# Ternary feed-forward weights kept as int8 in HBM, with loads that convert them

### Which function is being tuned?

```python
def _weight_quant(w):
    scale = 1.0 / jnp.clip(jnp.mean(jnp.abs(w)), 1e-05)
    wq = jnp.clip(jnp.round(w * scale), -1.0, 1.0) / scale
    ...
def _act_quant(x):
    scale = 127.0 / jnp.clip(jnp.max(jnp.abs(x), axis=-1, keepdims=True), 1e-05)
    xq = jnp.clip(jnp.round(x * scale), -128.0, 127.0) / scale
    ...
def _bitlinear(x, w):
    return jnp.einsum('bsi,oi->bso', _act_quant(x), _weight_quant(w))
gate = jax.nn.silu(_bitlinear(x, w_gate))     # w_gate, w_up: 4096 x 1024
up = _bitlinear(x, w_up)
return _bitlinear(gate * up, w_down)          # w_down: 1024 x 4096
...
x = x + _layernorm(attn(_layernorm(x)))       # x: 16 x 2048 x 1024
x = x + _layernorm(ffn(_layernorm(x)))
```

### What was edited?

The scratch tensors s_wg, s_wu and s_wd hold int8 in place of bf16. The staging buffer of the preparation is viewed as int8, with 1024 bytes a partition for a store in place of 2048. The loads of the feed-forward stage write bf16 buffers from int8 tensors, so the transfer converts. They move from SyncE's list to GpSimd's, and to its queue. Everything else stays, the stores to s_t, of which GpSimd issues each after its chunk, among it.

```diff
-    s_wg = dtn("s_wg", [INNER, D], BF16, "Internal")
-    s_wu = dtn("s_wu", [INNER, D], BF16, "Internal")
-    s_wd = dtn("s_wd", [INNER, D], BF16, "Internal")
+    s_wg = dtn("s_wg", [INNER, D], I8, "Internal")
+    s_wu = dtn("s_wu", [INNER, D], I8, "Internal")
+    s_wd = dtn("s_wd", [INNER, D], I8, "Internal")
...
-    ptst = lambda sl: wsA[:, 4096 + sl * 1024: 4096 + (sl + 1) * 1024]
+    wsA8 = wsA.bitcast(I8)
+    ptst = lambda sl: wsA8[:, 8192 + sl * 2048: 8192 + sl * 2048 + 1024]
...
-            t1 = DMA("y", lambda e, c=c, slw=slw: e.dma_start(
-                wsA[:, slw * 2048: slw * 2048 + 1024], s_wg[c * 128:(c + 1) * 128, :]), w)
-            t2 = DMA("y", lambda e, c=c, slw=slw: e.dma_start(
-                wsA[:, slw * 2048 + 1024: slw * 2048 + 2048], s_wu[c * 128:(c + 1) * 128, :]), ())
+            t1 = DMA("g", lambda e, c=c, slw=slw: e.dma_start(
+                wsA[:, slw * 2048: slw * 2048 + 1024], s_wg[c * 128:(c + 1) * 128, :]), w,
+                queue="g")
+            t2 = DMA("g", lambda e, c=c, slw=slw: e.dma_start(
+                wsA[:, slw * 2048 + 1024: slw * 2048 + 2048], s_wu[c * 128:(c + 1) * 128, :]),
+                (), queue="g")
...
-            dyd = DMA("y", lambda e, i2=i2, slw=slw: e.dma_start(
-                wsA[:, slw * 1024:(slw + 1) * 1024], s_wd[i2 * 128:(i2 + 1) * 128, :]), w)
+            dyd = DMA("g", lambda e, i2=i2, slw=slw: e.dma_start(
+                wsA[:, slw * 1024:(slw + 1) * 1024], s_wd[i2 * 128:(i2 + 1) * 128, :]), w,
+                queue="g")
```

More of the change, by code:

```diff
@@ L10 @@
 I16 = mybir.dt.int16
+I8 = mybir.dt.int8
 I32 = mybir.dt.int32
```

### What does the profiler show before the change?

How to read it: one execution, slowest core, us unless ns; L and a number is a source line. 1 busy time by engine, 2 the same in 40 slices (tenths; PEclk the granted TensorE clock), 3 DMA queues, 4 the chain that set the end, 5 groups by cost and what they waited for, 6 DMA issues and landing times.

```text
span 5835.2 us, 60966 instructions; the slowest of 8 cores (5783.2 to 5835.2 us)
## 1 busy us (share of the span) xinstructions
PE 3512.2 (60%) x14338; PEld 1421.7 (24%) x14338; DVE 2710.6 (46%) x4787; ACT 1374.5 (24%) x2710; POOL 439.9 (8%) x822
## 2 busy tenths in 40 slices
PE   0033367777776445777777548575858585757585
PEld 0022122222221122222222113132313131313131
DVE  5555411211221531222221167676767676767675
ACT  0033114444543012444445201010101010101010
POOL 0012000000002000000000201010101010101010
PEclk9955567776776756777777579797979797989798
DMA  7787200000000420000000145656565656665666
GB/s 226 221 268 233 76 8 6 7 6 7 6 7 3 141 62 8 7 6 7 6 10 4 23 126 168 204 186 204 186 206 183 208 182 204 186 204 184 204 186 206
DMA packets 305689, 667.18 MB, mean 114 GB/s; under 512 B 46280, under 2 KB 62664, under 8 KB 304328
## 3 DMA queue, kind: packets, MB, share of 16 engines
q1 hardware_dynamic: 236840, 469.87, 26.1%
q0 software_dynamic: 54688, 143.07, 7.1%
q10 hardware_dynamic: 13824, 50.34, 2.8%
HBM read 536.87 MB, written 130.02 MB: 114 GB/s over the span
## 4 chain that ended last, share of the span: by engine, by line
DVE 28%; PE 28%; issue 15%; DMA 14%; ACT 13%; DVEq 1%; POOL 1%; SPq 1%; ACTq 0%; POOLq 0%
PE pS L179 16%; PE pU L179 7%; ACT big L642 7%; PE pT L179 4%; DVE ln2f L948 3%; DVE wsB L944 3%; DVE ln2f L951 3%; DVE jF L931 3%; ACT jF L935 3%; DVE jF L1076 2%; DMA wsB<-s_t 2%; DVE i16a L1079 2%; DMA l_all<-rrow 1%; DMA s_wu<-wsA 1%; DVEq L1156 1%
## 5 line engine op out<-in xcount | busy, mean ns | idle before, releaser
L179 PE MATMUL pS<-big,wsA 128*128 128x512 bf16 x4096 | 948.7, 386 | 147.4 <-DVE ln2f L951 115.1
L179 PE MATMUL pS<-wsA,big 128*128 128x512 bf16 x2048 | 556.6, 422 | 396.4 <-DVE big L1084 302.6
L179 PE MATMUL pU<-big 128*65 128x512 bf16 x1280 | 568.3, 494 | 373.2 <-ACT big L642 346.8
L179 PEld LDWEIGHTS pS<-big,wsA 128*128 128x128 bf16 x4096 | 388.8, 99 | 705.5 <-issue 294.0
L571 DVE TENSOR_REDUCE statq<-big 128x8 f32<-128x512 bf16 x128 | 87.6, 684 | 904.4 <-ACT big L563 704.2
L179 PE MATMUL pS<-wqk,big 128*128 128x256 bf16 x2048 | 401.3, 379 | 136.5 <-DVE qkbuf L606 88.1
L642 ACT ACTIVATE big<-pT,mbias 128x512 bf16<-128x512 f32 x640 | 410.9, 685 | 218.6 <-PE pS L179 117.0
L642 ACT ACTIVATE big<-pS,mbias 128x512 bf16<-128x512 f32 x640 | 412.6, 692 | 18.2 <-PE pS L179 18.1
L179 PEld LDWEIGHTS pS<-wsA,big 128*128 128x128 bf16 x2048 | 196.1, 104 | 741.9 <-issue 597.1
L935 ACT ACTIVATE jF<-jF 128x512 f32<-128x512 f32 x256 | 161.2, 630 | 865.9 <-DVE jF L931 865.8
L179 PEld LDWEIGHTS pU<-big 128*65 128x65 bf16 x1280 | 157.0, 123 | 812.2 <-issue 803.0
(11 more groups left out here) (173 smaller groups left out, 4148.8 us busy)
## 6 DMA issues: line engine op xcount, KB each, us to landing
wsA<-s_wd SPq DMA_DIRECT2D x512, 256.0 KB, 4.8
wsA<-s_wg SPq DMA_DIRECT2D x256, 256.0 KB, 3.4
wsA<-s_wu SPq DMA_DIRECT2D x256, 256.0 KB, 3.7
s_t<-wsB POOLq DMA_DIRECT2D x256, 256.0 KB, 2.4
wsB<-s_t SPq DMA_DIRECT2D x256, 256.0 KB, 4.6
wsB<-x_in SPq DMA_DIRECT2D x64, 512.0 KB, 3.9
wsB<-s_x SPq DMA_DIRECT2D x64, 512.0 KB, 4.8
wsB<-wg ACTq DMA_DIRECT2D x32, 512.0 KB, 5.9
```

Of the source, the lines that this page charges most:

```text
L179: e.matmul(o, l, r, start=a, stop=b, tile_position=t_, skip_group_check=True),
```

### How fast was the old version?

| | before |
|---|---|
| time, median of 2 runs | 5836.2 us (5825.83 to 5846.58) |
| the profiled execution | 5836.9 us, span 5835.2 us |
| spans of the eight cores | 5783.2 to 5835.2 us |
| TensorE matmul busy | 3512.2 us (60%) |
| VectorE busy | 2710.6 us (46%) |
| ScalarE busy | 1374.5 us (24%) |
| GpSimd busy | 439.9 us (8%), 822 instructions |
| HBM read, written | 536.87 MB, 130.02 MB |
| from 2800 to 4835 us: TensorE, VectorE busy | 1341.05 us, 1153.48 us, DMA share 0.42 |

### What was predicted before the run?

The prediction took a serial chain per chunk, loads waiting behind the store on GpSimd's queue, as the bound: 9.3 us times 256, 2380 us, plus some 100, on 5820 us. It forecast 8300 us, range 7850 to 8900.

### Faster or slower?

New time over old: 1.413, so slower.

The changed kernel takes 8247.0 us (median of 9 runs, 8230.2 to 8258.3) against 5836.3 us (median of 8). The ratio is 1.413, with a 95% interval of 1.4106 to 1.4145.

A forecast was written before the change was run, and what follows sets the result against it.

The forecast's parts named there:

- The length of the chain: First half of the feed-forward stage: each chunk becomes a serial chain of 13.3 us against 4.04 before.
- 5.3 of matmuls: First half, each chunk: the 16 matmuls, with loads coming after the matmuls before them, take 5.3 us and more, not 3.61.
- 2.95 to the store's issue: First half, each chunk: 2.95 us from VectorE's first operation to the issue of the store to s_t.
- 1.08 for two issues: First half, each chunk: GpSimd spends 0.54 us on the store and 0.54 on the gate load, 1.08 together.
- 3.7 to landing: First half, each chunk: the up load takes 3.7 us from issue to landing.
- 0.3 for handovers: First half, each chunk: some 0.3 us for handovers within the chain.
- The number of chunks: First halves of eight blocks: 32 chunks each, 256 in all, at 9.3 us more apiece, 2380 us.
- The rest: Second half's first loads and the next block's, behind output stores: 12 us a block, some 100 us.
- What int8 brings: Halved reads and halved stores of the preparation bring little, since loads hardly set the end before; no size given.

### Why was the prediction right?

The change made the kernel 41% slower, 8247.0 us against 5836.3. The prediction said 8300 us, with a range of 7850 to 8900.

**The main cause is the order of one engine's list.** GpSimd issues the store of each chunk's product. The change put the weight loads on the same list, those of chunk c+1 behind the store of chunk c. The store must wait for TensorE and VectorE to finish chunk c, and the loads behind it wait too, though their buffers are free and they depend on nothing of chunk c. A chunk takes 13.68 us on average in place of 4.10. The proof is a kernel with all of the change in it, int8 and conversion and GpSimd as issuer, and only the loads moved three chunks forward on the list: 5863.8 us. In the other direction, the old kernel with bf16 and no weight loads on GpSimd, but with the store put between SyncE's loads, took 7978.8 us.

This fits what the Trainium skill says in "PSUM — Partial Sum Buffer", section "Engine vs sequencer instructions", that GpSimd's queue is a strict FIFO; the traces agree: GpSimd idled 12.09 us ahead of a store, and no load of the next chunk was issued in that time.

**The length of the chain.** The prediction summed 13.3 us a chunk, from 5.3 of matmuls, 2.95 to the store's issue, 1.08 for two issues, 3.7 to landing and 0.3 for handovers. The trace has 5.99, 2.96, 1.06, 3.45 and 0.18, together 13.64, and 13.68 on average. Two terms were off in opposite ways, and it is luck that they partly cancel: the matmuls were put too low, and the time from the up load's issue to the matmuls too high (3.7 and 0.3 for handovers, against 3.45 and 0.18). The 5.3 came from the first chunks of the first block in the old trace, where the loads also came after the matmuls; without such a stretch the matmuls would have been put at 3.61. It was the shorter of the two bursts read there, 5.30 and 6.41 us; their mean, 5.86, is close to the 5.93 us that the changed kernel took on average (1518.5 over 256).

**Why the matmuls got slower.** The prediction took 5.3 us in place of 3.61 from that stretch, without saying why matmuls are longer there. The granted clock of the changed kernel through one burst of matmuls and the waiting after it (stretch, length, TensorE busy, clock, DMA share, GB/s):

```profile
6609.30:6610.30 1.00, 1.00 (x3) 0.50 0.00 0
...
6612.30:6613.30 1.00, 1.00 (x4) 0.50 0.00 0
6613.30:6614.30 1.00, 1.00 (x4) 0.57 0.00 0
6614.30:6615.30 1.00, 1.00 (x5) 1.00 0.00 0
6615.30:6619.00 3.70, 0.00 (x0) 0.81 0.00 0
6619.00:6622.90 3.90, 0.00 (x0) 0.50 0.64 202
```

A burst begins at 1.2 GHz (0.50) after 7.6 us without a matmul, reaches 2.4 GHz only near its end, and falls back while TensorE waits. In the kernel before, the clock is 1.00 all through a stretch of a first half (length, busy time of TensorE, its weight loads, VectorE, ScalarE and GpSimd, then the clock, DMA share and GB/s):

```profile
4990.00:5110.00 120.00, 105.97 (x470) 43.61 (x468) 99.59 (x149) 18.26 (x29) 16.20 (x30) 1.00 0.63 182
```

The slower matmuls are 2.4 of the 9.6 us lost a chunk (5.99 less 3.61), and 570 us of matmul time over the kernel (1518.5 less 948.7): a quarter of the loss follows from the waiting, at second hand. With the loads ahead again it is gone: 3.61 us a burst. The Trainium skill describes this in "TensorE: Matmul & The Clock Gate", section "HAM oscillation — how this bites in real kernels": when a group of matmuls is followed by a wait for a transfer, each next group starts at the low clock. The trace agrees, at 0.50 for the first 4 us of the burst.

**The number of chunks.** The prediction charged 256 chunks at 9.3 us, 2380 us. The first halves lost 2374.1 us, which is 248 intervals at 9.6. The loss per chunk was put some 3% too low and the count some 3% too high, and by luck these cancel.

**The rest.** 100 us were foreseen for the places where loads stand behind output stores, 12 a block. They cost 58 us, 7.2 for each of seven blocks and 8.0 at the end. This term was sized too high. Eight microseconds are lost where the second pass of a block begins.

**What int8 brings.** The prediction called it little, and it is. The preparation ends some 14 us earlier: the last matmul of its transposes ends at 565 us, against 579 before (medians of the eight cores) and 582 in the kernel with bf16 tensors and its loads on GpSimd's list in the same order. That bf16 kernel took 8310.7 us, 64 more than the changed one; half of the difference lies in the second halves, where a load of s_wd lands in 4.5 us and not in 3.5 (medians). With the order put right the kernel with int8 still takes 5863.8 us, 0.5% more than before the change: VectorE sets 4.04 us a chunk, the loads of the old kernel were hidden already, and some 60 us are lost in the second halves, where the first loads of the second pass stand behind an output store. The change paid for a resource that was not short, HBM reads, which fell by 134 MB. That the loads had to leave SyncE is due to the conversion: the Trainium skill says in "DMA: Bandwidth & Descriptors", section "SWDGE vs HWDGE vs iDMA", that a cast in a transfer needs GpSimd as issuer; no run here shows that.

### What carries over to other kernels?

When a load moves to another engine's list, read that list first: whatever waits on it blocks everything behind it, so a load for a later step must stand ahead of the store of this step; three chunks ahead, with four buffers, gave the whole first half back here. Free buffers are no prefetch; look at when the load is issued, and at whether the issuing engine idled before the instruction in front of it. Price the exposed chain with the clock that TensorE is granted after such gaps, not with the clock of the busy kernel, and look in the old trace for a stretch that already runs that way, and take the mean of its rows.

### What did the hardware show beside it?

A load that converts int8 to bf16 is not slower than a plain one: 3.2 us from issue to landing against 3.5 for 256 KB of bf16, both issued by GpSimd. It does take more packets: in the feed-forward stage GpSimd's queue moved 173568 with the conversion and 108032 without, 64 more for each of the 1024 loads.

GpSimd spends 0.55 us on each issue, SyncE 0.32 to 0.40 in the timelines above. GpSimd's stores also start later behind the same VectorE operation: 0.61 us after its end (6604.18 to 6604.79) against 0.13 with SyncE (4911.77 to 4911.90).

In the feed-forward stage GpSimd stands still at fixed places of its list, with no wait that the profile shows. In the kernel with bf16 loads on GpSimd's list:

```profile
5012.18 0.54 POOL L911 DMA_DIRECT2D wsA<-s_wg  x1
5015.24 0.54 POOL L914 DMA_DIRECT2D wsA<-s_wu  x1 [2.53 <-issue]
```

That chunk took 16.4 us. It is not chance. On each of the eight cores, in the changed kernel, in the one with its loads three chunks ahead and in the one with bf16 loads alike, a stop of some 2.5 us stands behind 585, 903, 1221, 1539 and 1751 transfers that GpSimd has issued since the start of the kernel, and all these numbers are multiples of 106 apart. In the changed kernel the store behind 691 transfers and the one behind 1009 start 3.19 us after the VectorE operation that they wait for, and not 0.61. The four intervals of 16 us or more among the changed kernel's 248 all fall on such places. With the loads ahead a stop in front of a load does not show in the period, as nothing waits for that load yet. What makes the stops was not found.
